# Limits and differences of a warping on the matrix engine, and a shared expert's upward products in three passes

**Profiler page.** How to read it: one execution, slowest core, us unless ns; L and a number is a source line. 1 busy time by engine, 2 the same in 40 slices (tenths; PEclk the granted TensorE clock), 3 DMA queues, 4 the chain that set the end, 5 groups by cost and what they waited for, 6 DMA issues and landing times.

```text
span 291.2 us, 5909 instructions
## 1 busy us (share of the span) xinstructions
PE 251.9 (87%) x1498; PEld 189.4 (65%) x1498; DVE 200.4 (69%) x831; ACT 149.6 (51%) x424; POOL 145.7 (50%) x218
## 2 busy tenths in 40 slices
PE   7898999887295039899999889999899999999993
PEld 2456776773142014467686565667899999999982
DVE  4999997761999986989577747575455555555550
ACT  2788989433976203447546332121465556565650
POOL 6937773473000000222147677672067777777777
PEclk9999999999579558999999979999999999999998
DMA  7999931221100000000102122153625444535340
GB/s 196 312 326 388 324 73 43 51 57 46 35 22 0 0 1 0 2 1 0 41 10 77 45 64 91 48 142 95 157 28 67 61 60 65 70 54 66 35 38 3
DMA packets 35688, 23.23 MB, mean 80 GB/s; under 512 B 8400, under 2 KB 32976, under 8 KB 35536
## 3 DMA queue, kind: packets, MB, share of 16 engines
q1 hardware_dynamic: 28020, 18.25, 22.4%
q0 software_dynamic: 6496, 4.24, 10.9%
q10 hardware_dynamic: 1140, 0.36, 0.6%
HBM read 14.60 MB, written 8.57 MB: 80 GB/s over the span
## 4 chain that ended last, share of the span: by engine, by line
PE 53%; DVE 23%; POOL 10%; issue 9%; ACT 2%; DMA 1%; SPq 1%; DVEq 0%; ACTq 0%; POOLq 0%
PE bank L1081 7%; POOL out L1416 7%; PE bank L1083 7%; PE bank L1069 6%; PE bank L1361 5%; DVE bn L165 3%; PE bank L978 3%; PE bank L933 3%; PE bank L979 3%; PE bank L724 3%; PE bank L980 3%; PE bank L1369 2%; DVE R L793 2%; DVE xn L186 2%; PE bank L988 2%
## 5 line engine op out<-in xcount | busy, mean ns | idle before, releaser
L1416 POOL DMA_INDIRECT out<-loan,xs x38 | 58.8, 1549 | 32.6 <-issue 16.9
L178 POOL TENSOR_TENSOR rstds<-ve,half 128x4 f32<-128x4 f32 x24 | 24.8, 1033 | 48.4 <-DVE ve L176 39.2
L1060 POOL DMA_INDIRECT routed<-pay,pos_i x32 | 31.6, 987 | 12.3 <-issue 6.7
L1085 ACT ACTIVATE loan<-bank 128x512 f32<-128x512 f32 (+1 forms) x24 | 14.2, 593 | 38.6 <-PE bank L1081 24.9
L1361 PE MATMUL bank<-w_sb,h_ffn 128*128 (+1 forms) x228 | 31.9, 276 | 1.4 <-ACT h_ffn L1391 1.4
L1400 DVE TENSOR_TENSOR loan<-bank,loan 128x352 f32<-128x352 f32 x38 | 19.9, 525 | 17.3 <-ACT loan L1380 17.2
L1361 PEld LDWEIGHTS bank<-w_sb,h_ffn 128*128 128x128 f32 (+1 forms) x228 | 28.4, 191 | 2.7 <-issue 1.9
L978 PE MATMUL bank<-w_hi,xs_hi 128*128 x76 | 27.8, 365 | 0.8 <-DVE xr L1185 0.8
L1081 PE MATMUL bank<-xT,w_sh 128*128 128x512 f32 (+1 forms) x48 | 26.2, 627 | 0.7 <-ACT xT L973 0.7
L1155 ACT CAST xs_hi<-bank 128x128 fp32r<-128x128 f32 x38 | 10.1, 267 | 31.9 <-PE bank L1361 28.8
L1159 DVE TENSOR_TENSOR xs_lo<-bank,xs_hi 128x128 fp32r<-128x128 f32 x38 | 11.0, 290 | 21.8 <-ACT xs_hi L1155 21.8
(11 more groups left out here) (240 smaller groups left out, 632.1 us busy)
## 6 DMA issues: line engine op xcount, KB each, us to landing
xs<-routed SPq DMA_DIRECT2D x38, 65.0 KB, 2.1
w_sb<-in_w SPq DMA_DIRECT2D x7, 352.0 KB, 8.3
xr<-in_x SPq DMA_DIRECT2D x8, 256.0 KB, 5.5
cn<-in_ctx SPq DMA_DIRECT2D x8, 256.0 KB, 6.3
cT<-in_ctxT SPq DMA_DIRECT2D x8, 256.0 KB, 6.3
out<-xr SPq DMA_DIRECT2D x8, 256.0 KB, 2.5
w_sb<-in_w SPq DMA_DIRECT2D x8, 192.0 KB, 10.4
dist<-d SPq DMA_DIRECT2D x7, 128.0 KB, 2.0
```

The lines of the kernel that those rows point to most:

```text
L178: return pool_done(pool.tensor_tensor(rstds[:, k, s], ve[:, k, s], half[:, s], ALU.pow))
L1060: pool.indirect_dma_start(routed, bass.IndirectOffsetOnAxis(ap=pos_i[:, n:n + 1], axis=0), pay[:, n, :], None, bounds_check=TABLE - 1).the ...
L1416: pool.indirect_dma_start(out_rows, bass.IndirectOffsetOnAxis(ap=xs[:, s % XB, ROW - 1:ROW].bitcast(U32), axis=0), y[:, s % 4, :], None, b ...
```

**Old kernel.**

| | us |
|---|---|
| median of 3 runs | 292.62 (292.35 to 292.64) |
| the profiled execution | 292.49 |
| its span in the trace | 291.2 |
| busy: TensorE products | 251.9 (87%) |
| busy: VectorE | 200.4 (69%) |
| busy: ScalarE | 149.6 (51%) |
| busy: GpSimd | 145.7 (50%) |

**Reference program.**

```python
# x, ctx: (64, 64, 128)
x = x + attn(layernorm(x))            # gate, tanh value, scan over 256 steps, output product
# warping, for each sequence (small = ctx, large = layernorm(x)):
D = sqrt(max(aa + bb - 2 a @ b.T, 0)) # 64 x 64 distances
R[i][j] = D[i][j] + min(R[i-1][j], R[i][j-1], R[i-1][j-1])
# walk back from the corner to the origin by the smallest of the three neighbours;
# expanded[j] = sum of small[i] over the visited (i, j)
x = x + expanded
# experts, on layernorm(x):
shared = (silu(h @ sw1.T) * (h @ sw3.T)) @ sw2.T          # hidden width 352
e, p   = top 1 of sigmoid(h @ router.T + bias)
routed = (silu(h @ ew1[e].T) * (h @ ew3[e].T)) @ ew2[e].T * p
x = x + 0.5 / (0.5 + p) * shared + routed / (0.5 + p)
```

**Change tried.** In the warping, blocks are now four of seven rows and one of four. The limits are two single-rate products accumulated in a bank (column numbers through an identity, then `yu` through the same identity), and the scan reads them from there. The differences of the first four blocks are two more products (`F` shifted, minus `F`) and an eviction by ScalarE; the last block's stay on VectorE. The pieces of the weight split use three banks instead of five; seven of them stand at other steps, three go behind the last row, and two new ones split the shared expert's upward weight. The bounds come as a sum and a difference out of accumulated products, so that middle and reach are two half-width instructions each. In the shared expert each chunk from the second on has its turned tokens split in two parts (`split_x`: a cast on ScalarE, a subtraction on VectorE), and an upward product is three fp32r passes.

```diff
-            ROWS = [slice(0, 16), slice(16, 28), slice(28, 32)]
+            ROWS = [slice(0, 7), slice(7, 14), slice(14, 21), slice(21, 28), slice(28, 32)]
...
-            LOW = bank[2:5] + bank[6:8]
+            LOW, STOP, STEP = bank[2:5], bank[0:2], bank[6:8]
...
             def stops(k):
-                after(dve, m_up[r.stop - 1])
-                m_stop[k] = dve_done(dve.tensor_tensor(stop[:, r, 1:], yu[:, r, :], even[:, None, :].to_broadcast([P, n, T]), ALU.add))
+                o = STOP[k % 2][:, 0:n * (T + 1)]
+                after(pe, m_pads, m_mirror, m_F.get(k - 2))
+                pe_done(pe.matmul(o, one_b[:, :], even_pad[:, None, :].to_broadcast([P, n, T + 1]), start=True, stop=False))
+                after(pe, m_up[r.stop - 1])
+                m_stop[k] = pe_done(pe.matmul(o, one_b[:, :], yu[:, r, :].rearrange("q i j -> q (i j)"), start=False, stop=True))
             def spread(k):
-                m = dve_done(dve.tensor_tensor_scan(*flat, 0.0, ALU.max, ALU.min))
+                m_F[k] = dve_done(dve.tensor_tensor_scan(*flat, STOP[k % 2][:, 0:n * (T + 1)], 0.0, ALU.max, ALU.min))
+            def step_by_tensor(k):
+                o = STEP[k % 2][:, 0:n * T]
+                after(pe, m_F[k], m_dF.get(k - 2))
+                pe_done(pe.matmul(o, one_b[:, :], F[:, r, 1:], start=True, stop=False))
+                m = pe_done(pe.matmul(o, less_b[:, :], F[:, r, 0:T], start=False, stop=True))
+                after(act, m)
+                m_dF[k] = act_done(act.copy(dF[:, r, :].rearrange("q i j -> q (i j)"), o))
...
-            stops_at = {r.stop + 1: k for k, r in enumerate(ROWS)}
+            stops_at = {r.stop: k for k, r in enumerate(ROWS) if r.stop < HT2}
+            split_at = {8: 0, 10: 1, 12: 2, 15: 3, 17: 4, 19: 5, 22: 6}
+            step_at = {r.stop + 5: k for k, r in enumerate(ROWS) if r.stop + 5 <= HT2}
...
-            after(pe, m_row, m_mirror)
+            after(pe, m_row, m_mirror, m_F[len(ROWS) - 2])
             m_sw = pe_done(pe.matmul(SW[:, 0:T + 1], swap[:, :], last, start=True, stop=True))
+            stops(len(ROWS) - 1)
+            step_by_tensor(len(ROWS) - 2)
...
-            after(dve, m_dF[len(ROWS) - 1])
+            row_block = {r.stop - 1: k for k, r in enumerate(ROWS)}
             for i in range(HT2 - 1, 0, -1):
-                after(dve, m)
+                after(dve, m, m_dF[row_block[i]] if i in row_block else None)
...
+                if i % 2 == 0:
+                    k = first + (HT2 - 2 - i) // 2
+                    if k < len(PIECES):
+                        high_part(k)
...
-            for k in range(2):
-                m = pe_done(pe.matmul(WT[:, k * Q:(k + 1) * Q], Wd[:, k, :, :].rearrange("q a i -> q (a i)"), both[:, :], start=True, stop=True))
+            pe_done(pe.matmul(WT[:, 0:Q], lines[0], both[:, :], start=True, stop=False))
+            m_sum = pe_done(pe.matmul(WT[:, 0:Q], lines[1], both[:, :], start=False, stop=True))
+            pe_done(pe.matmul(SW[:, 0:Q], lines[0], apart[:, :], start=True, stop=False))
+            m_paths = pe_done(pe.matmul(SW[:, 0:Q], lines[1], both[:, :], start=False, stop=True))
...
+        def split_x(c):
+            b, a = c % 2, slice(c * CW, (c + 1) * CW)
+            after(act, old("xT", c), old("up", c - 2))
+            m = mark("xT_hi", c, act_done(act.copy(xT_hi[:, b, :], xT[:, a])))
+            after(dve, m)
+            mark("xT_lo", c, dve_done(dve.tensor_tensor(xT_lo[:, b, :], xT[:, a], xT_hi[:, b, :].bitcast(F32), ALU.subtract)))
...
-            m_a = pe_done(pe.matmul(RING[a][0:kw, :], w13_sh[:, wa], xc, start=True, stop=True))
+                after(pe, old("xT_hi", c), old("xT_lo", c), free.get(("ring", a)))
+                m_a = pe_done(three(RING[a][0:kw, :], (sh_hi[:, wa], sh_lo[:, wa]), xc))
+                after(pe, free.get(("ring", u)))
+                m_u = mark("up", c, pe_done(three(RING[u][0:kw, :], (sh_hi[:, wu], sh_lo[:, wu]), xc)))
```

More of the change, by code:

```diff
@@ L100, in program @@
         cn = sb("cn", [P, NT, D])
-        bounds = sb("bounds", [P, 2, NT])
+        middle = sb("middle", [P, NT])
+        reach = sb("reach", [P, NT])
         def fetch_table(func):
@@ L731, in program, with pieces @@
             weights = {}
-            def block(k):
-                return slice(k * CW, min((k + 1) * CW, NE * 2 * HID))
-            def high_part(k):
-                a = block(k)
-                after(act, m_w13[a.start // (2 * HID)], m_w13[(a.stop - 1) // (2 * HID)])
-                weights["hi", k] = act_done(act.copy(hi_flat[:, a], raw_flat[:, a]))
-                o = LOW[k % len(LOW)][:, 0:a.stop - a.start]
-                after(pe, m_w13[a.start // (2 * HID)], m_w13[(a.stop - 1) // (2 * HID)], weights.get(("lo", k - len(LOW))))
-                pe_done(pe.matmul(o, ident[:, :], raw_flat[:, a], start=True, stop=False))
+            def pieces(flats, wide, loads):
+                cuts = [slice(a, min(a + CW, loads[1] * wide)) for a in range(0, loads[1] * wide, CW)]
+                return [tuple(f[:, a] for f in flats) + (loads[0][a.start // wide], loads[0][(a.stop - 1) // wide]) for a in cuts]
@@ new lines, in program, with rest_bank @@
+            PIECES = pieces((raw_flat, hi_flat, lo_flat), 2 * HID, (m_w13, NE))
+            PIECES += pieces((w13_sh, sh_hi, sh_lo), 2 * HID, ({0: m_w13[SH]}, 1))
+            def rest_bank(k):
+                return LOW[k % len(LOW)][:, 0:PIECES[k][0].shape[1]]
+            def high_part(k):
+                raw, hi, lo, m1, m2 = PIECES[k]
+                after(act, m1, m2)
+                weights["hi", k] = act_done(act.copy(hi, raw))
+                o = rest_bank(k)
+                after(pe, m1, m2, weights.get(("lo", k - len(LOW))))
+                pe_done(pe.matmul(o, ident[:, :], raw, start=True, stop=False))
@@ L744, in high_part @@
                 pe.wait_ge(*weights["hi", k])
-                weights["rest", k] = pe_done(pe.matmul(o, minus_r[:, :], hi_flat[:, a], start=False, stop=True))
+                weights["rest", k] = pe_done(pe.matmul(o, minus_r[:, :], hi, start=False, stop=True))
             def low_part(k):
-                a = block(k)
                 act.wait_ge(*weights["rest", k])
-                weights["lo", k] = act_done(act.copy(lo_flat[:, a], LOW[k % len(LOW)][:, 0:a.stop - a.start]))
+                weights["lo", k] = act_done(act.copy(PIECES[k][2], rest_bank(k)))
@@ L781, in program @@
             SW, WT = bank[1], bank[0]
-            for i in range(HT2 + 2):
+            split_at = {8: 0, 10: 1, 12: 2, 15: 3, 17: 4, 19: 5, 22: 6}
+            first = len(split_at)
+            step_at = {r.stop + 5: k for k, r in enumerate(ROWS) if r.stop + 5 <= HT2}
+            for i in range(HT2 + 1):
                 before, here = R[:, i % RR, :], R[:, (i + 1) % RR, :]
@@ L805, in program @@
                         low_part(k - 1)
[L806 to L807 removed]
+                if i == 24:
+                    low_part(first - 1)
                 if i in stops_at:
@@ L902, in program @@
         TOTAL = ROUTE[:, 384:384 + NE]
-        m = dve_done(dve.tensor_tensor(middle[:, :], bounds[:, 0, :], bounds[:, 1, :], ALU.add))
-        m2 = dve_done(dve.tensor_tensor(reach[:, :], bounds[:, 1, :], bounds[:, 0, :], ALU.subtract))
-        after(dve, m)
-        m_mid = dve_done(dve.tensor_scalar(middle[:, :], middle[:, :], -0.5, None, ALU.mult))
-        after(dve, m2)
-        m_reach = dve_done(dve.tensor_scalar(reach[:, :], reach[:, :], 0.5, 0.125, ALU.mult, ALU.add))
         OWN = 2
```

84 lines of the change are left out of this document (58 added, 26 removed).

**After the run.** The kernel now needs 1.3% less time.

The changed kernel took 289.06 us (median of 4 runs, 286.76 to 291.2), the kernel before 292.49 beside it: a ratio of 0.987, 95% interval 0.982 to 0.992. By the medians 2.9 to 3.4 us were gained, where 4.3 were forecast. The traced execution took 291.2, the longest of ten; the other nine lie between 286.8 and 289.8, and why they scatter is part of the answer.

A forecast was written before the change was run, and what follows sets the result against it. It took VectorE to bound the warping, and TensorE the shared expert with GpSimd's 32 row puts almost as late. 1.2 + 0.8 + 3.8 - 1.5 = 4.3 off 292.5 gave 288.2 us, range 285.0 to 291.0.

The forecast's parts named there:

- A: Warping: limits and differences leave VectorE, 1.2 us gained (from -0.6 to 1.6).
- B: End of the warping, up to the first mask input: fewer VectorE instructions and earlier products, 0.8 us gained (0.3 to 1.0).
- C: Shared expert: upward products as three passes, limited by GpSimd's chain of puts, 3.8 us gained (3.0 to 4.2).
- D: First expert tiles: half clock after a longer TensorE wait right before them, 1.5 us lost (0 to 3.4).
- The 2.2 of removed work: Warping, VectorE: additions and subtractions gone, less longer scans and fewer instruction starts, 2.2 us gained.
- the wait at the meeting: Warping: the swap product now stands behind the fourth scan, so VectorE loses 0.6 us.
- The 0.4 for the second scan: Warping: second scan waits for limits and gates from TensorE and ScalarE at half clock, 0.4 of 0 to 1.7 us lost.
- The third rival: Clock stays at half through the whole warping, making the kernel slower: 296.2 us, chance 0.07.
- the earlier idle end of TensorE may cost 0.2 of clock: End of the warping: TensorE finishing its products before the walk does may cost 0.2 us of clock right after.
- First positions, 0.8: Shared expert: two subtractions fill 1.4 of VectorE's 2.22 us wait, so the first positions come 0.8 us earlier.
- The run of 16, 1.3 more: Shared expert: GpSimd's 1.34 us wait for VectorE goes, so the run of 16 puts starts 2.1 us earlier.
- The last eight puts, 1.4 more: Shared expert: their 1.68 us wait for positions shrinks to the usual 0.3 through TensorE's gain, 1.4 us more.

The follow-up runs named there:

- e5: Changed kernel with the stores of chunks 4 and 5 moved behind the first four tiles' loads: 289.20 us, ratio 0.990 to the kernel before.
- e7: Changed kernel with one pass instead of three for each of the 42 upward products: 287.03 us, ratio 0.984 to the kernel before.
- e1: Warping part of the change alone, put on the kernel before: 290.24 us, ratio 0.994 to the kernel before.
- e0: Changed kernel again, no edit, for a second trace: 289.31 us, ratio 0.990 to the kernel before.
- e4: Changed kernel with ten products of ones in front of the last chunk's turns, filling the pause near 166: 287.97 us, ratio 0.986 to the kernel before.
- e6: Changed kernel with 24 instead of 16 products of ones in the walk back and ten before the last turns: 287.52 us, ratio 0.985 to the kernel before.
- e9: Kernel before with ten products of ones in front of the last chunk's turns, nothing else: 290.87 us, ratio 0.995 to the kernel before.
- e11: Upward products alone on the kernel before, with ten products of ones before the last turns: 289.88 us, ratio 0.993 to the kernel before.
- e2: Upward products alone, with the warping of the kernel before: 291.12 us, ratio 0.997 to the kernel before.
- e10: Warping part alone on the kernel before, with ten products of ones before the last turns: 288.71 us, ratio 0.988 to the kernel before.
- e12: Changed kernel with ten products of ones before the last turns and without the seven xT low-part subtractions: 286.09 us, ratio 0.980 to the kernel before.
- e3: Changed kernel with 24 instead of 16 products of ones at row 16 of the walk back: 288.24 us, ratio 0.988 to the kernel before.

**Why the prediction was right, and where its steps were wrong.**

The time was right to within 1 us (289.1 for 288.2). In the warping A came by the reasons given, and B was mostly lost to the clock. In the shared expert two steps failed, in opposite directions: C brought 2.8 less than forecast, and the 1.5 set aside in D were not spent. That these errors partly cancelled is luck.

**A, 1.2 forecast, 1.72 measured** (27.15 to 25.43). The 2.2 of removed work less the wait at the meeting (0.72 for the 0.6 forecast) would be 1.5, a little less than what came. The 0.4 for the second scan did not come: it ran at 84.96 without a wait. The mechanism is real, though, and depends on when the clock is back: in e5 and e7, where it was at half until 83 and 82 instead of 81, that scan waited 0.36 and 0.16. A scan of 455 elements that reads its limits from a bank took 1.09 to 1.10, what the elements alone explain; pricing the bank at nothing was right, and the 0.3 us by the Trainium skill ("VectorE: DVE Perf Modes", section "The TRN2 errata") are not seen. The third rival did not come.

**B, 0.8 forecast.** e1 shows 0.81 from `least` to the first put (50.66 to 49.85). The traced executions of the changed kernel lose most or all of it (50.72, and 50.42 in e0): the five pieces and the products of ones ended 1.96 us ahead of the path products, the clock fell right behind, and the eight products of ones took 3.12 instead of 1.89. The step "the earlier idle end of TensorE may cost 0.2 of clock" was the mis-sized one: 1.3 us, the difference between e4 and e6, which had the pause filled. It is the clock and not the pause that costs: in e5 the same 1.96 us brought no fall, the eight products took 1.89, and the first put came after 49.43, as in e6.

**C, 3.8 forecast, about 1.0 measured** (e9 against e11). The pairs took what they should (steps of 0.23 a pass, about 1.4 for six), and the limit was the chain of puts, as argued (e7). But three links of that chain were misjudged.
- First positions, 0.8: 0.36 in e2, 0.13 in e11. "Two subtractions now stand ahead of it ... together they fill 1.4 of the 2.22" took VectorE's wait there for room. That wait ended with TensorE's rank product, and the first subtraction was paid earlier: it stretched GpSimd's `shift` by 0.40, and the turns that follow it through ScalarE came 0.45 later (e2).
- The run of 16, 1.3 more: 0.76 in the changed kernel, 0.98 in e2. Of GpSimd's wait of 1.34 us, 0.55 stayed, since its input moved by less.
- The last eight puts, 1.4 more: nothing (30.82 to 30.79). This step took the wait of 1.68 at 188.64 for a consequence of TensorE's length. It came from the half clock at 169 (e9: no wait, 29.42), and the changed kernel meets a longer fall in the same place. With the clock up the run of puts is even 0.6 longer than in e9 (30.0), and most of that is the next point.

**What no step had: a subtraction on VectorE stretches work on GpSimd.** `shift` above is one case. In e4 the put that began 0.14 us behind the start of a subtraction took 1.40 instead of 0.97, while the put ahead of it, which began 0.15 behind the start of a multiply of the same size, took 0.97. VectorE's timeline of e4, then GpSimd's:

```profile
168.12 0.69 DVE L1164 TENSOR_TENSOR h_ffn<-bank,loan 128x512 f32<-128x512 f32 x1
169.40 0.69 DVE L1044 TENSOR_TENSOR xT_lo<-xT,xT_hi 128x512 fp32r<-128x512 f32 x1 [0.59 <-ACT xT_hi L1042]
```

```profile
168.27 0.97 POOL L1124 DMA_INDIRECT routed<-pay,pos_i  x1 [0.30 <-DVE pos_i L1114]
169.54 1.40 POOL L1124 DMA_INDIRECT routed<-pay,pos_i  x1 [0.31 <-ACT xT_hi L1042]
```

Overlap 0.55, lengthening 0.43. In e0 a subtraction at 169.87 and a put at 170.21 overlap by 0.35, and the put took 1.20. Without subtractions (e9, e10, e12) the run is 29.4; of e4's 0.58 more, 0.43 is this put and 0.11 a later one at 186.59 (1.09), which began within a smaller VectorE instruction that also reads two operands from SBUF. The subtractions' operands all lie in SBUF; the multiply reads one from a bank. The Trainium skill ("SBUF — State Buffer", section "SBUF: two separate sides") says that VectorE with two SBUF inputs and a GpSimd instruction that reads SBUF exclude each other for the whole instruction, whichever starts first; where the subtraction started first these numbers agree with it, less some 0.12 us. Where the put started first they do not: in e4 a put at 184.04 and a subtraction at 184.35 overlap by 0.66 and take their usual 0.97 and 0.69. The multiply does not stretch a put in e9 either (at 176.03, overlap 0.58 with a put of 0.97).

**D, -1.5 at the tiles: did not happen** in either trace of the changed kernel. The pause that it counted on, 2 to 3 us ahead of the first tile, was 0.69 in the first trace, and there was none in e0. The step's size was fair (e2, where it did happen, lost 1.9 against 89.8, e12 1.2), its place wrong: the fall came behind TensorE's pause of 2.24 near 166. The prediction let that one "stay or lengthen" at no cost, since TensorE had time to spare. TensorE had; the positions had not. Late positions delay the last eight puts (a wait of 1.50 at 186.30) and SyncE's fills. With fills and stores issued 4.3 us ahead of the last put its landing takes 2.8 to 3.0, with 1.8 it takes 4.3 to 4.9 (stores' start to last put, and last put to load, in e3, e4, e6, e11 and in the two traces of the changed kernel). Filling the pause gave 1.3 us (e4).

**The sum.** On even ground, with the pause near 166 filled, the change is worth 2.9 us: 2.2 for A and B, 1.0 for C. The 2.9 to 3.4 measured compares two kernels that meet that fall in part of their executions (by the mean clock, before in 37 of 57, the changed one in five of ten), and each at its own price. The intervals of these ratios are some 0.5% to either side, not the 0.2% that the prediction took a measurement to resolve.

**Left open:** what decides whether the clock falls behind a given pause. Pauses of 2.24 us near 166 brought a fall in both traces of the changed kernel as well as in e5 (2.23), and none in e2 (2.23) and e3 (2.25); 1.77 did in before and not in e1; 1.96 at 111 did in the changed kernel and not in e5. Nor is it shown why e2 and e12 fell at the tiles and e3, e4 and e6 did not, with nearly the same waits. Of e12's 1.9 us, 0.7 have no trace.

**What to carry to other kernels.**

Before pricing a shorter stretch on one engine, find the chain that ends behind it (here 32 puts of 1.28 us on another engine) and move that chain link by link: 19 us less of TensorE's work brought 2.3. A wait in the trace is room for new work only if the thing waited for does not itself hang on the engine that gets the work, or on one that this work slows. Where one kernel's times lie in two groups, look for a pause behind which the clock falls in some executions; filling it with products that nobody reads (ten, 2.3 us) gave 1.3 to 1.8 us and, in the changed kernel, a spread of 0.4 instead of 2.4.

**What was not expected of the hardware.**

- A put by GpSimd, 0.97 us, took up to 1.40 when it began within a VectorE subtraction with both inputs in SBUF, and a `shift` of 0.20 took 0.60 to 0.64.
- With seven small fills and two stores issued late (the stores 1.8 instead of 4.3 us ahead of the last put), its landing was 1.3 to 2.2 us longer.
- Pauses of the same length on TensorE, in the same place, brought a fall of the clock in one execution and none in another.
